# Moving the dt work of the next image behind the scan, and the softmax denominators through DRAM

## Chip, core and metric

The kernel runs on one core of a Trainium2 chip. The metric is the device time of one launch in microseconds (us). The names of the engines are those of the profile: PE (TensorE), DVE (VectorE), ACT (ScalarE), POOL (GpSimd), SP (SyncE, which issues nearly all DMAs here).

## What is computed

Sixteen images of 192 channels and 32x32 pixels pass through four layers, each fed with a group norm of its input and added to it:

```python
x = x + L0(_gn(x))   # attention: 6 heads of 32 channels, softmax over 1024 tokens
x = x + L1(_gn(x))   # selective scan in 4 directions, 16 states a channel
x = x + L2(_gn(x))   # depthwise 3x3, the 30 largest scores a channel as a mask
x = x + L3(_gn(x))   # chunked state space layer, 12 heads
# in L0
attn = jax.nn.softmax(attn, axis=-1)
out = jnp.einsum('bhnm,bhmd->bhnd', attn, v)
# in L1
dt = jax.nn.softplus(dts + dt_projs_bias)
dA = jnp.exp(dtt[..., None] * A)
h = h * dA + (dtt * ut)[..., None] * bt[:, :, None, :]
y = jnp.einsum('bkdn,bkn->bkd', h, ct)
```

## The kernel before

After the weights are loaded, a first block runs the **front** of image 0 alone. The front is L0 plus everything that L1's scan reads: the image load, a group norm, the q, k, v projections, the attention of three pairs of heads, the output projection, the next group norm, B, C and dt, and dt*u. It leaves B, C, dt, dt*u, the attention's result and its norm in DRAM. Then a loop over 16 images runs three stages for image b, with a barrier at each end: the **scan** (L1) of image b together with the front of image b+1, and then the **tail**, which is the end of L1, then L2 and L3 of image b.

The scan has 96 **steps**, each over 128 rows of 1024 positions. For each step ACT writes the decay to PSUM (`decay`, L1051, one PSUM buffer, so it waits for the scan before it), the state input dt*u*B is multiplied (`state_input`, L1161 on POOL or L1092 on DVE), DVE scans (L1116), POOL multiplies the state by C (L1177), and PE adds up four steps at a time (L949). `on_pool(i)` says which engine makes the input of step i; DVE makes 24 of the 96. The steps' dt and dt*u blocks are spread by SP from DRAM two and three blocks ahead (`spread_dt` L989, `spread_du` L994).

The front is written as 192 **half steps** (`hs`). Each engine's program takes two of them in each scan step, `hs = 2i` before step i's own instruction and `hs = 2i+1` behind it. What stands where is set by hand:

```python
        ROUGH = [16, 48, 80]
        MAX_ROWS = [49, 85, 121]
        UNITS = [(52, 2), (88, 2), (124, 1)]
        DT_AT = (163, 165, 167, 175, 177, 179)
        LN_AT = (171, 183)
        DT_END = (174, 175, 176, 186, 187, 188)
```

`ROUGH` are 32 score matmuls a pair (L618), each with a row maximum on DVE (L826). `UNITS` are 16 units a pair: scores (L643), exponentials on ACT (L769), the weighted sums of v with the denominators beside them (L655). Each eight units ACT copies the sums to `OC` (L761), DVE inverts the denominators in two pieces of 128x256 (L839) and multiplies them on (L844). `project_out` (L668) and the addition to the image (L806) follow, then the norm, `lowered` (L679), and for each of six dt units a matmul (L691), a linear part (ACT L788), a clamp (DVE L868), an exponential (ACT L792), a logarithm (ACT L797), a maximum (DVE L872) and dt*u (POOL L582).

In the tail PE sums the last products, DVE takes them (`taken`, L1107), centres (L1130), scales (L1136), adds (L1142). POOL clears the border of L2's image (L1217) and makes its taps (L1219). L2 and L3 follow.

## Time and profile before

| what | us |
|---|---|
| median of three runs | 13427.34 |
| lowest and highest of them | 13389.12, 13440.8 |
| the profiled execution's own time | 13412.41 |
| its span, first to last instruction | 13410.6 |
| busy: PE, DVE, ACT, POOL | 9473.3, 9534.0, 4473.4, 7993.7 |
| before the first scan | 516 |
| mean length of a pass of the loop, the rest over 16 | 806 |

No engine is busy for more than 71% of the span. The loop has stages with different limits, so the sections below read one pass of it, that from 5336 us on (its scan, then its tail). The time of a stage is what its slowest chain of waits takes. A group of rows of one line gives its count, its total and the mean of one; the idle time behind the bar is that of its engine just before it, with what ended it.

### The profile page before, as it was taken

The numbers are of one execution on the slowest core, as the hardware profiler recorded it, in microseconds if no ns is written. First come the engines' busy times: TensorE is split into PE (matmuls) and PEld (weight loads), VectorE is DVE, ScalarE is ACT, GpSimd is POOL, SyncE is SP. The second block draws the span as 40 slices with busy tenths as digits, with TensorE's granted clock in tenths as the row PEclk, the third lists the DMA queues.
The fourth block names the chain that finished last, engine by engine and source line by source line (L and its number), as shares of the span: only waits on it lengthen the run. The fifth ranks groups of instructions, "written<-read, shape, count | busy, mean of one in ns | idle before, by whom it ended". The sixth has DMA issues, their size and how long they took to land. (4 is left out here: it accounts for less than half of the span.)

```text
span 13410.6 us, 90003 instructions
## 1 busy us (share of the span) xinstructions
PE 9473.3 (71%) x27880; PEld 2792.7 (21%) x27880; DVE 9534.0 (71%) x8534; ACT 4473.4 (33%) x5488; POOL 7993.7 (60%) x3576
## 2 busy tenths in 40 slices
PE   7676767677676775767677676786767777676786
PEld 1112122121211212122121211212112121211212
DVE  2486877768777686877768777676777868777686
ACT  1342333423333242333423333242333423333242
POOL 0473856737476573756737566473756737566474
PEclk9676767677676776767677677777767777677777
...
GB/s 11 97 115 52 117 77 92 120 44 109 59 115 97 67 114 54 112 77 83 119 48 106 68 105 107 56 113 46 122 86 77 119 53 107 68 104 108 54 114 47
DMA packets 328560, 1151.86 MB, mean 86 GB/s; under 512 B 47647, under 2 KB 48911, under 8 KB 327935
## 3 DMA queue, kind: packets, MB, share of 16 engines
...
q0 software_dynamic: 1520, 0.78, 0.0%
...
## 5 line engine op out<-in xcount | busy, mean ns | idle before, releaser
L1177 POOL TENSOR_TENSOR arena<-arena 128x1024 f32<-128x1024 f32 x1536 | 3815.6, 2488 | 1320.1 <-DVE arena L1116 1314.0
L1116 DVE TENSOR_TENSOR_SCAN arena<-ps,arena 128x1024 f32<-128x1024 f32 x1536 | 3506.3, 2283 | 984.5 <-ACT ps L1051 800.7
L1161 POOL TENSOR_TENSOR arena<-arena 128x1024 f32<-128x1024 f32 x1152 | 2963.2, 2572 | 1171.3 <-issue 717.2
L949 PE MATMUL ps<-arena,sel_y 128*32 128x512 f32 x6144 | 2043.5, 805 | 1084.0 <-POOL arena L1177 1084.0
L1051 ACT ACTIVATE ps<-arena,v_na 128x1024 f32<-128x1024 f32 x1536 | 1719.2, 1119 | 2817.8 <-DVE arena L1116 2673.5
L826 DVE TENSOR_REDUCE arena<-ps 128x1 bf16<-128x512 f32 x1632 | 1109.0, 680 | 860.0 <-PE ps L618 858.8
L769 ACT ACTIVATE arena<-ps 128x512 f32<-128x512 f32 x1632 | 885.5, 595 | 2177.9 <-PE ps L643 2177.9
L618 PE MATMUL ps<-arena 32*128 32x512 bf16 x1632 | 793.0, 486 | 924.2 <-DVE arena L826 923.1
L643 PE MATMUL ps<-arena 33*128 33x512 f32 x3264 | 1234.2, 842 | 175.0 <-ACT arena L753 129.7
L655 PE MATMUL ps<-arena 128*64 128x512 f32 x3264 | 1178.2, 809 | 12.4 <-ACT arena L761 7.7
L1092 DVE TENSOR_TENSOR arena<-arena 128x1024 f32<-128x1024 f32 x384 | 1087.4, 2832 | 0.0
L949 PEld LDWEIGHTS ps<-arena,sel_y 128*32 128x32 f32 x6144 | 402.3, 136 | 2349.1 <-POOL arena L1177 1202.0
L396 PE MATMUL ps<-g_mv,c_group 128*128 128x3 f32 (+1 forms) x528 | 141.2, 363 | 998.9 <-DVE g_mv L353 998.9
L618 PEld LDWEIGHTS ps<-arena 32*128 32x128 bf16 x1632 | 155.5, 95 | 2269.2 <-DVE arena L826 1523.6
L1768 POOL MEMSET arena<- 128x4624 f32 x16 | 63.2, 3951 | 909.2 <-DVE X L1253 909.2
L1623 POOL TENSOR_SCALAR arena<-arena,v_mcw 128x640 f32<-128x640 f32 x144 | 164.3, 1144 | 701.4 <-ACT arena L1521 701.4
L1367 PE MATMUL ps<-XN,w_x 64*128 64x512 f32 (+3 forms) x512 | 508.2, 1126 | 36.6 <-DVE XN L378 36.6
L1613 DVE SCALAR_TENSOR_TENSOR arena<-arena,v_mcw 128x1024 f32<-128x1024 f32 (+1 forms) x384 | 456.9, 1190 | 13.1
L643 PEld LDWEIGHTS ps<-arena 33*128 33x128 f32 x3264 | 310.3, 233 | 684.0 <-ACT arena L769 313.6
...
L582 POOL TENSOR_TENSOR arena<-arena,XN 128x1024 f32<-128x1024 f32 x51 | 152.1, 2996 | 425.6 <-DVE arena L872 425.6
L839 DVE RECIPROCAL arena<-arena 128x256 f32<-128x256 f32 x204 | 353.4, 1733 | 73.6 <-ACT arena L761 73.6
...
## 6 DMA issues: line engine op xcount, KB each, us to landing
arena<-scan_dtu SPq DMA_DIRECT2D x770, 512.0 KB, 4.8
arena<-scan_dt SPq DMA_DIRECT2D x770, 512.0 KB, 6.0
arena<-scan_bc SPq DMA_DIRECT2D x260, 512.0 KB, 7.8
scan_dt<-arena SPq DMA_DIRECT2D x68, 512.0 KB, 3.4
scan_dtu<-arena SPq DMA_DIRECT2D x68, 512.0 KB, 2.7
...
XI<-in_x SPq DMA_DIRECT2D x17, 512.0 KB, 4.8
```

Of the source, the lines that this page charges most:

```text
L618: nc.tensor.matmul(bank(3), QR[at:at + DH, t, Q * j:Q * j + Q], KR[at:at + DH, t, HALF * m:HALF * m + HALF], start=True, stop=True).then_i ...
L643: nc.tensor.matmul(bank(e), KK[r, t, Q * j:Q * j + Q], QQ[r, t, HALF * m:HALF * m + HALF], start=True, stop=True).then_inc(a_st, 1)
L655: mm = nc.tensor.matmul(bank(2)[64 * e:64 * e + 64, :], V[:, j, 2 * t + e, :], PT[:, 2 * (u % 2) + e, :], start=(j == 0), stop=(j == 7))
L769: nc.scalar.activation(PT[:, 2 * (u % 2) + e, :], bank(e), ACT.Exp, scale=DH ** -0.5).then_inc(a_e, 1)
L826: nc.vector.reduce_max(MXH[:, i // 2, i % 2:i % 2 + 1], bank(3), AX.X).then_inc(a_m, 1)
L949: mm = nc.tensor.matmul(ps[3][32 * q:32 * q + 32, HALF * h:HALF * h + HALF], sel_y[:, r, :], step[:, i % NBUF, HALF * h:HALF * h + HALF], ...
L1051: nc.scalar.activation(ps[2][:], dtr[:, i // 2 % DTR, :], ACT.Exp, scale=v_na[:, at:at + 1]).then_inc(m_da, 1)
L1092: nc.vector.tensor_tensor(step[:, i % NBUF, :], dur[:, i // 2 % DUR, :], Bb[2 * (k // 2) + f], ALU.mult).then_inc(m_buv, 1)
L1116: nc.vector.tensor_tensor_scan(step[:, i % NBUF, o], ps[2][:, o], step[:, i % NBUF, o], 0.0, ALU.mult, ALU.add).then_inc(m_h, 1)
L1161: pool.tensor_tensor(step[:, i % NBUF, :], dur[:, i // 2 % DUR, :], Bb[2 * (k // 2) + f], ALU.mult).then_inc(m_bup, 1)
L1177: pool.tensor_tensor(step[:, i % NBUF, :], step[:, i % NBUF, :], Cb[2 * (k // 2) + f], ALU.mult).then_inc(m_hc, 1)
L1367: mm = nc.tensor.matmul(ps[p][0:n, half(h)], w[0:m, c, lo:lo + n], XN[0:m, c, half(h)], start=(c == 0), stop=(c == 1))
```

## The change

1. **dt.** The six logarithms, maxima and dt*u products leave the half steps. They become `setup_act`, `setup_dve` and `setup_pool`, called behind the scan's steps; DVE's are split around `taken(3)` and the centring, POOL's around `conv_pool`. Their stores (`setup_sp`) and the first blocks of the next scan follow there. The wait for all stores (`f_out`) moves from `conv_pool` to the start of L3.
2. **Softmax.** SP moves the unnormalised sums from `OC` to `OA` and the denominators to DRAM, reads those back as 128 rows of 16, DVE inverts these 16 columns, SP writes them to DRAM and spreads them over the heads' rows, and DVE multiplies `OA` once for heads 0 to 3 and once for heads 4 and 5. Each hand-over is a DMA and a wait.
3. **Image.** The image of the front after is loaded in the tail, no longer at the scan's start. X is used as scratch for the spread inverses and for B and C, so the attention's result is read back to X at step 93 and not at step 4.
4. **Order.** The half steps change (below), and `on_pool` gives DVE 16 inputs and not 24.

```diff
-        RD = area([HALF])
+        DEN = area([PAIRS, 2 * L // 128])
         OA = area([2, L])
-        PAIRS = HEADS // 2
+        RDB = X
+        XD = X
-        XD = area([2, L])
-        TT = area([3, L])
-        DT = area([4, L])
-        DU = area([3, L])
+        TT = area([6, L])
+        DT = area([6, L])
...
-        ROUGH = [16, 48, 80]
-        MAX_ROWS = [49, 85, 121]
-        UNITS = [(52, 2), (88, 2), (124, 1)]
-        DT_AT = (163, 165, 167, 175, 177, 179)
-        LN_AT = (171, 183)
-        DT_END = (174, 175, 176, 186, 187, 188)
+        ROUGH = [12, 46, 80]
+        MAX_ROWS = [45, 81, 117]
+        UNIT = [[48 + 2 * k for k in range(16)], [84 + 2 * k for k in range(16)], [120 + 3 * k // 2 for k in range(16)]]
+        DT_AT = (171, 173, 175, 177, 179, 181)
         def bank(i):
...
+                t, m = sums_at(hs - 1)
+                if t is not None:
+                    sp.wait_ge(a_oc, 2 * t + m + 1)
+                    for e in range(2):
+                        rows, c = rows_of_head(2 * t + e)
+                        sp.dma_start(OA[rows, c, HALF * m:HALF * m + HALF], OC[64 * e:64 * e + DH, :]).then_inc(a_u, 16)
+                    sp.dma_start(den_d[2 * t:2 * t + 2, HALF * m:HALF * m + HALF], OC[DH:128:64, :]).then_inc(a_u, 16)
+                for t in range(PAIRS):
+                    both = den_d[2 * t:2 * t + 2, :].rearrange("h (p f) -> (h p) f", p=64)
+                    if sums_at(hs - 3) == (t, 1):
+                        sp.wait_ge(a_u, 96 * (t + 1))
+                        sp.dma_start(DEN[:, t, :], both).then_inc(a_dl, 16)
+                    if sums_at(hs - 6) == (t, 1):
+                        sp.wait_ge(a_rd, t + 1)
+                        sp.dma_start(both, DEN[:, t, :]).then_inc(a_ds, 16)
+                    if sums_at(hs - 8) == (t, 1):
+                        sp.wait_ge(a_ds, 16 * (t + 1))
+                        if t == 0:
+                            sp.wait_ge(s_out, stored)
+                        for h in (2 * t, 2 * t + 1):
+                            rows, c = rows_of_head(h)
+                            sp.dma_start(RDB[rows, c, :], den_d[h:h + 1, :].to_broadcast([DH, L])).then_inc(a_rl, 16)
+                if hs == 159:
                     sp.wait_ge(a_x, 4)
                     for c, m in enumerate(CT):
...
+        def setup_sp(sp, image):
+            for u in range(6):
+                sp.wait_ge(m_dt, u + 1)
+                for rows, to in dt_rows(dt_d, image, u):
+                    sp.dma_start(to, DT[rows, u, :]).then_inc(m_wd, 16)
+            for u in range(6):
+                sp.wait_ge(m_du, u + 1)
+                for rows, to in dt_rows(du_d, image, u):
+                    sp.dma_start(to, TT[rows, u, :]).then_inc(m_wu, 16)
             sp.wait_ge(f_x, 64)
             sp.wait_ge(m_bw, 32)
+            sp.wait_ge(m_wd, 128)
+            sp.wait_ge(m_wu, 128)
+            sp.sem_inc(f_out, 1)
...
+        def setup_act(act):
+                act.wait_ge(m_e, u + 1)
+                nc.scalar.activation(DT[:, u, :], DT[:, u, :], ACT.Ln, bias=1.0).then_inc(m_ln, 1)
+        def setup_dve(dve, units):
+            for u in units:
+                dve.wait_ge(m_ln, u + 1)
+                nc.vector.tensor_tensor(DT[:, u, :], TT[:, u, :], DT[:, u, :], ALU.max).then_inc(m_dt, 1)
+        def setup_pool(pool, units):
+            for u in units:
+                pool.wait_ge(m_dt, u + 1)
+                if u == 3:
+                    pool.wait_ge(m_t, 2)
+                pool.tensor_tensor(TT[:, u, :], DT[:, u, :], source(u), ALU.mult).then_inc(m_du, 1)
...
-                for k in (2, 4, 5):
-                    t, m = sums_at(hs - k)
-                    if t is None:
-                        continue
-                    w = 2 * t + m
-                    if k < 5:
-                        dve.wait_ge(a_oc, w + 1)
-                        cols = slice(HALF // 4 * (k - 2), HALF // 4 * k)
-                        nc.vector.reciprocal(RD[:, cols], OC[:, cols]).then_inc(a_rd, 1)
-                    else:
-                        dve.wait_ge(a_rd, 2 * w + 2)
-                        for e in range(2):
-                            h, r = 2 * t + e, 64 * e
-                            nc.vector.tensor_tensor(OA[DH * (h % 4):DH * (h % 4) + DH, h // 4, HALF * m:HALF * m + HALF],
-                                                    OC[r:r + 32, :], RD[r + 32:r + 64, :], ALU.mult).then_inc(a_o, 1)
-                if hs == 143:
+                t, m = sums_at(hs - 5)
+                if m == 1:
+                    dve.wait_ge(a_dl, 16 * (t + 1))
+                    nc.vector.reciprocal(DEN[:, t, :], DEN[:, t, :]).then_inc(a_rd, 1)
+                t, m = sums_at(hs - 10)
+                if m == 1 and t >= 1:
+                    c, n = t - 1, CT[t - 1]
+                    dve.wait_ge(a_rl, 32 * (t + 1))
+                    dve.wait_ge(a_u, 96 * (t + 1))
+                    nc.vector.tensor_tensor(OA[0:n, c, :], OA[0:n, c, :], RDB[0:n, c, :], ALU.mult).then_inc(a_o, 1)
+                if hs == 157:
                     add(0)
...
-            return i % 4 != 1
+            return i % 6 != 1
...
-        def ahead(sp, image):
+        def ahead(sp, image, after):
+            sp.wait_ge(m_bw, 32)
             states(sp, image, 0, p_b)
+            outputs(sp, image, 0, p_c)
+            sp.wait_ge(f_x, 64)
+            load_image(sp, after)
+            setup_sp(sp, image)
...
-                if i == 4:
-                    sp.wait_ge(s_out, 32 * b + 1)
+                if i == 93:
+                    sp.wait_ge(m_dtp, 6)
...
+            setup_act(act)
...
+            setup_dve(dve, range(0, 4))
             taken(3)
...
+            setup_dve(dve, range(4, 6))
...
-            pool.wait_ge(f_out, 1)
...
                     scan_pool(pool, b, front_pool(pool))
+                    setup_pool(pool, range(0, 2))
                     conv_pool(pool)
+                    setup_pool(pool, range(2, 6))
                     mix_pool(pool)
```

In the order of instructions, DVE's part between the last row maximum and the addition of the attention to the image reads as follows before. The places are scan steps 62 to 79; L1116 is the scan, L1092 a state input, L839 and L844 the inversion and multiplication, L806 the addition.

```order
L839 RECIPROCAL arena<-arena 128x256
L1092 TENSOR_TENSOR arena<-arena 128x1024
L844 TENSOR_TENSOR arena<-arena 32x512 x2
L1116 SCALAR_TENSOR_TENSOR arena<-ps,arena 128x1024 x3
L839 RECIPROCAL arena<-arena 128x256
L806 SCALAR_TENSOR_TENSOR XI<-ps,v_pb,XI 128x512 x2
L342 BN_STATS g_st<-XI 128x6
L342 BN_STATS g_st<-XI 64x6
L1116 SCALAR_TENSOR_TENSOR arena<-ps,arena 128x1024
L839 RECIPROCAL arena<-arena 128x256
L1092 TENSOR_TENSOR arena<-arena 128x1024
L844 TENSOR_TENSOR arena<-arena 32x512 x2
```

With the change the same place reads so (L1155 is the scan, L1131 the input, L877 the inversion, L884 the multiplication, L847 the addition).

```order
L877 RECIPROCAL arena<-arena 128x16
L1155 SCALAR_TENSOR_TENSOR arena<-ps,arena 128x1024 x3
L884 TENSOR_TENSOR arena<-arena,X 64x1024
L1155 SCALAR_TENSOR_TENSOR arena<-ps,arena 128x1024
L847 SCALAR_TENSOR_TENSOR XI<-ps,v_pb,XI 128x512 x2
L1131 TENSOR_TENSOR arena<-arena 128x1024
L847 SCALAR_TENSOR_TENSOR XI<-ps,v_pb,XI 128x512 x2
L344 BN_STATS g_st<-XI 128x6
```

The two additions stood two scans apart (the other one follows behind the rows shown); now there is one scan between the multiplication that they wait for and the first of them, and none between the two.

DVE's end of the scan reads so with the change (L619 is the maximum, L1146 `taken(3)`, L1170 the centring, L1177 the scaling); before, the rows of L619 stood between the steps.

```order
L1155 SCALAR_TENSOR_TENSOR arena<-ps,arena 128x1024 x4
L619 TENSOR_TENSOR arena<-arena 128x1024 x4
L1146 TENSOR_TENSOR arena<-arena,ps 64x1024
L1170 TENSOR_TENSOR arena<-arena,ps 128x512
L1170 TENSOR_TENSOR arena<-arena,ps 64x512
L1170 TENSOR_TENSOR arena<-arena,ps 128x512
L1170 TENSOR_TENSOR arena<-arena,ps 64x512
L619 TENSOR_TENSOR arena<-arena 128x1024 x2
L1177 TENSOR_TENSOR arena<-arena 128x512
```

POOL's end of the scan before (L1177 is the product, L582 dt*u, L1217 and L1219 the preparation of L2):

```order
L582 TENSOR_TENSOR arena<-arena 128x1024 x2
L1177 TENSOR_TENSOR arena<-arena 128x1024
L582 TENSOR_TENSOR arena<-arena 128x1024
L1177 TENSOR_TENSOR arena<-arena 128x1024
L1217 MEMSET arena 128x2312
```

And with the change (L1218 is the product, L627 dt*u, L1257 and L1259 the preparation):

```order
L1218 TENSOR_TENSOR arena<-arena 128x1024 x3
L627 TENSOR_TENSOR arena<-arena,XN 128x1024 x2
L1257 MEMSET arena 128x2312
L1259 ISA
L1259 TENSOR_SCALAR arena<-c_ident,v_cw 128x128 x9
L627 TENSOR_TENSOR arena<-arena,XN 128x1024
L627 TENSOR_TENSOR arena<-arena 128x1024 x3
```

All six dt*u products now stand behind the last product of the scan, two ahead of the preparation of L2 and four behind it.

## Rows read from the trace of the kernel before

**Rows 1.** The page: the span.
```profile
span 13410.6 us, 90003 instructions
```

**Rows 2.** Windows: stretch, its length, busy us (x instructions), PE clock, DMA share, GB/s.
```profile
5336.00:5892.00 556.00, 382.01 (x1064) 91.82 (x1064) 445.62 (x295) 207.49 (x253) 431.95 (x175) 0.71 0.46 120
5892.00:5956.00 64.00, 27.93 (x60) 11.74 (x60) 51.04 (x71) 14.44 (x18) 6.74 (x11) 0.72 0.23 51
5956.00:6142.00 186.00, 155.81 (x576) 64.51 (x576) 105.31 (x157) 48.63 (x60) 53.45 (x35) 0.74 0.01 4
```

**Rows 3.** Windows of the scan line L1116 alone (its busy us and count).
```profile
5336.00:5381.00 45.00, 18.54 (x9) 0.65 0.81 200
5381.00:5473.00 92.00, 36.21 (x16) 0.71 0.38 95
5473.00:5663.00 190.00, 82.16 (x36) 0.78 0.49 122
5663.00:5740.00 77.00, 27.42 (x12) 0.80 0.33 82
5740.00:5813.00 73.00, 29.69 (x13) 0.59 0.41 115
5813.00:5892.00 79.00, 25.12 (x11) 0.60 0.46 138
```

**Rows 4.** Groups by line, 5336 to 5892.
```profile
L1177 POOL TENSOR_TENSOR arena<-arena 128x1024 f32<-128x1024 f32 x96 | 237.5, 2478 | 88.9 <-DVE arena L1116 88.5
L1161 POOL TENSOR_TENSOR arena<-arena 128x1024 f32<-128x1024 f32 x72 | 183.7, 2551 | 75.6 <-issue 47.5 <-PE ps L949 28.1
L1092 DVE TENSOR_TENSOR arena<-arena 128x1024 f32<-128x1024 f32 x24 | 77.9, 3244 | 0.0
L839 DVE RECIPROCAL arena<-arena 128x256 f32<-128x256 f32 x12 | 20.8, 1733 | 0.0
L844 DVE TENSOR_TENSOR arena<-arena 32x512 f32<-32x512 f32 x12 | 17.3, 1443 | 0.4
L872 DVE TENSOR_TENSOR arena<-arena 128x1024 f32<-128x1024 f32 x6 | 16.8, 2828 | 0.0
L582 POOL TENSOR_TENSOR arena<-arena,XN 128x1024 f32<-128x1024 f32 x3 | 8.9, 2981 | 0.0
L582 POOL TENSOR_TENSOR arena<-arena 128x1024 f32<-128x1024 f32 x3 | 7.9, 2661 | 0.0
```

**Rows 5.** Line L1092, same stretch: duration in ns, min/median/max.
```profile
L1092 DVE TENSOR_TENSOR arena<-arena x24: 1191/2542/10453, 5338.3 to 5855.3; 128x1024 f32<-128x1024 f32 x24
```

**Rows 6.** Timeline of ACT, start of the next scan.
```profile
6170.28 1.12 ACT L1051 ACTIVATE ps<-arena,v_na 128x1024 f32<-128x1024 f32 x1 [7.38 <-DMA arena<-scan_dt]
```

**Rows 7.** Timeline of PE, DVE, ACT: second projection, its addition, last copy of B, C.
```profile
5749.85 8.09 PE L668 MATMUL ps<-arena,w_p 128*128 128x512 f32 x8 [5.58 <-DVE arena L844]
5757.97 0.75 DVE L806 SCALAR_TENSOR_TENSOR XI<-ps,v_pb,XI 128x512 f32<-128x512 f32 x1 [1.61 <-PE ps L668]
5794.13 0.59 ACT L781 ACTIVATE arena<-ps 76x512 f32<-76x512 f32 x1 [1.65 <-PE ps L679]
```

**Rows 8.** Timeline of POOL and DVE, end of the scan and start of the tail.
```profile
5872.38 5.62 POOL L582 TENSOR_TENSOR arena<-arena 128x1024 f32<-128x1024 f32 x2
5882.55 2.33 POOL L1177 TENSOR_TENSOR arena<-arena 128x1024 f32<-128x1024 f32 x1
5892.39 2.02 POOL L1217 MEMSET arena<- 128x2312 f32 x1 [7.50 <-DVE arena L1107]
5891.06 1.21 DVE L1107 TENSOR_TENSOR arena<-arena,ps 64x1024 f32<-64x1024 f32 x1 [11.77 <-PE ps L949]
5903.59 2.49 DVE L1136 TENSOR_TENSOR arena<-arena 128x512 f32<-128x512 f32 x4 [5.60 <-ACT arena L1072]
```

**Rows 9.** DMAs: KB each, median us from issue to landing; then one line's min/median/max.
```profile
arena<-scan_dt SPq DMA_DIRECT2D x770, 512.0 KB, 6.0
scan_dtu<-arena SPq DMA_DIRECT2D x68, 512.0 KB, 2.7
DMA to landing us min/median/max: 4.2/6.0/12.9
```

218 lines of the change are left out of this document (99 added, 119 removed).

## Prediction

> **What bounds the kernel now.** I first read the span and cut one pass of the loop into stages. The scan takes 556 of 806 us up to the sums' end, the rest 250 [rows 1, 2]. In the scan DVE is busy for 446 us, POOL for 432, PE for 382: no engine fills it. Then the windows of the scan line, which give the pace: they hold 8 (and the start of the ninth), 16, 36, 12, 13 and 11 steps, at 5.3 to 5.8 us each in the first three and 6.4, 5.6 and 7.2 in the last three, where two units a step, the norm and the dt work stand [rows 3]. Last the groups by line, for what each engine does in a step. POOL has a product of 2.48 and, in three steps of four, an input of 2.55: 4.4 us a step. It waits 88.5 us for scans, so it isn't the bound yet, but it is next. DVE's own scan takes 2.3 us; all else on DVE stands in front of a scan, and a scan that is late holds ACT and POOL as well. So DVE's other work is what the scan's length answers to, with PE's waits beside it, and POOL's 4.4 us is the floor.
>
> **The change, by engine.** DVE loses in the scan 12 inversions (20.8), 12 multiplications (17.3), 6 maxima (16.8), and 8 of 24 inputs at 3.24 (26.0): 81 us [rows 4]. It gains two multiplications of 128x1024 with two SBUF operands. The trace has none of these; the nearest row is the maximum L872, the same shape, at 2.8, so 6 us, with L1092's least and longest, 1.2 and 10.5, as bounds [rows 4, 5]. The inversion of 16 columns has no row; 1/16 of L839's 1.73 below and the whole of it above, three times, is 0.3 to 5; I take 1. Net: -74 us. POOL loses six products dt*u (16.8) and gains 8 inputs (20.4): no relief, and its steady step goes from 4.4 to 2.48 + 5/6 of 2.55 = 4.6 us [rows 4]. PE's work is the same. I now go through the six stretches of [rows 3].
>
> *Start, 45 us.* The fifth decay waits 7.38 us for its dt block [rows 6]. The DMAs run at 200 GB/s here [rows 3], and of what stands ahead of that block 1 MB of image goes: 5 us. Front work beside it is hidden. **-5.**
>
> *Steps 8 to 23, 92 us.* Two inputs fewer on DVE, 6.5 us. **-6.**
>
> *Steps 24 to 59, 190 us.* DVE loses three inputs, six inversions and three pairs of multiplications: 9.7 + 10.4 + 8.7 = 29 us. The floor is 36 x 4.6 = 166, so 24 at most can come; nothing at the least, if PE's and DVE's hand-overs keep the pace. Scores, sums and row maxima are untouched and the step pace is already 5.3; I take a little under the middle. **-11** (0 to -24).
>
> *Steps 60 to 71, 77 us.* One input, five inversions and two pairs go (18 us), one multiplication comes (3). The third pair's 16 units, two in each step before, take three steps for four. Floor 55. **-11** (0 to -22).
>
> *Steps 72 to 84, 73 us.* Steps 72 to 77 hold only the scan and the DMA round trip: 6 x 4.6 + 2 = 30. Then the projection. Its two halves were two scans apart, and each took 8.09 us of PE at the granted 0.59, near the lower level; DVE waited 1.6 [rows 3, 7]. Now PE can't start before DVE's last multiplication, DVE does one scan, and both additions stand ahead of the next: 2 x 8.1 + 2 = 18 us for one step in place of 4.6. At the higher level the halves would cost about half, so 10 us is the lower bound. From the second addition to the last copy of B and C it was 5794.7 - 5758.7 = 36 us [rows 7], a chain of short steps that isn't shortened. 30 + 18 + 36 = 84 (76 to 88). **+11.** Here the change gives back what it earned two stretches earlier.
>
> *Steps 85 to 95 and the last sums, 79 us.* Eleven steps at the floor are 51; from the last scan's end to DVE taking the sums it is some 12 us, DVE's wait before L1107 [rows 8]. Three products dt*u stood between the last three products of the scan, 8 us [rows 8], and go behind them. 63, and 1 for the maxima below. **-15.**
>
> Sum of the scan: -5 - 6 - 11 - 11 + 11 - 15 = -37 us.
>
> *Tail.* Six logarithms on ACT start right behind the last decay, and ACT is idle until the squares. Four maxima fall into DVE's 11.77 us of waiting ahead of L1107, two into the 5.60 ahead of L1136 [rows 8]. Alone a maximum takes 1.2, as L1092 does at its shortest, but both engines read two SBUF operands: the same operation took up to 10.45 while POOL worked [rows 5]. Without that, all six cost nothing. With it, POOL's last product may wait behind maxima (1.2 each, two of them), and the scaling L1136 behind one of POOL's four later products (2.7). POOL was idle for 7.5 us before L1217 [rows 8], which hides its first two. I take **+4** over what stands in the scan; if the cover is gone it is +17, DVE's 16.8 again [rows 4]. The stores land in 2.7 us [rows 9], some 45 us ahead of L3, where they are now waited for. The image's load and the first blocks fall in the tail, with DMA share 0.01 [rows 2].
>
> The Trainium skill bears on this: "SBUF — State Buffer", section "SBUF: two separate sides", has DVE with two SBUF inputs and a reading GpSimd operation exclude each other for the whole instruction. By that rule each of six maxima can wait out a POOL product, 6 x 2.5 = 15 us, and the change would come near the +17 case; the rows agree in kind, 1.2 against 10.45.
>
> *Before the first scan.* The round trip of DMAs has nothing beside it, and six products stand behind each other: two landings of 2.7 to 6.0, and three products of 2.7 [rows 4, 9]. **+14**, once.
>
> Sum: 16 x (-37 + 4) + 14 = -514 us. The profiled execution's own time was 13412.4 (its span and 1.8), 15 under the median of the runs; 13412 - 514 = 12898. I say 12900.
>
> **Rivals.**
>
> *The scan falls to POOL's floor.* In steps 24 to 71 all 24 and 22 us come, and the projection runs at the higher clock (8 less). That is 24 + 22 - 22 + 8 = 32 us a pass more: 12900 - 512 = 12390. For it: POOL waits 88.5 us for scans [rows 4]. Against: PE is a second coupling, and its clock was 0.80 in a stretch where it was wanted most.
>
> *The moved work is paid in the tail.* +17 in place of +4: 13 x 16 = 208 more, 13110. For it: the contention above. Against: 17 us of DVE waiting to fall into.
>
> *PE's and ACT's hand-overs keep the pace.* Nothing comes in steps 8 to 71: 28 us a pass less, 12900 + 448 = 13350. For it: DVE's idle time before row maxima and scans; against: the input of 10.45 us stood alone in its step.
>
> *The hand-overs of the softmax stall SP, and it is slower.* SP takes its waits in order. In a pass there are three round trips, with two landings each that SP waits for, and five that DVE waits for: eleven, each issued about one step (4.6 us) ahead. If SP stands, it doesn't spread the next dt and du blocks either. A landing took 6.0 in the median for a dt block and 12.9 at the longest [rows 9]. At 6.0 it is 1.4 us each, part of it hidden by the blocks' own lead; from 4.6 + 33 / 11 = 7.6 us a landing the gain is gone; at 12.9, 11 x 8.3 = 91 us a pass less the 33, 13412 + 930 = 14340, an upper bound. I would expect some 13650. Against: these DMAs are small, and stores landed in 2.7.
>
> *The change does nothing:* DVE hidden behind POOL throughout. The rows exclude it, since POOL waits for DVE.
>
> **Numbers.** Chances: forecast (12650 to 13050) 0.42, floor 0.22, tail 0.14, hand-overs 0.12, SP stalls 0.10. Of the hand-overs' 0.12 half lies within 0.5% of the median (13360 to 13494). Half a per cent, 67 us, is about what a measurement of this kernel tells from no change. Faster: 0.42 + 0.22 + 0.14 + 0.06 = 0.84; same 0.07; slower 0.09. The range leaves out the lower half of the floor case and the stalls: 12480 to 13300. The forecast's own range is 12650 to 13050.
>
> **What would show it.** Right: the scan stretch near 519 us and not 556; steps 85 to 95 at about 4.6; POOL busy for over 80% of the scan; a hole of 12 to 14 us of DVE before the projection's additions, once a pass; DVE's total down by some 1100 us; the tail from the sums to L2 within 5 us of before. Wrong: ACT's decays waiting for dt blocks in mid-scan, DVE's inversions or multiplications waiting for DMAs for over 3 us each, or L1136's and L1142's successors stretched beyond POOL's products.

## The result, and the profile after

The changed kernel takes 13375.05 us (median of 5 runs, 13371.35 to 13379.39), the kernel before, run beside it, 13433.69 (5 runs, 13389.12 to 13440.8). The ratio is 0.9956, interval 0.9941 to 0.9971: 59 us, where 514 were forecast. The work left DVE as forecast; the time did not follow it. One execution of a kernel can be about 1% longer than its others on the same chip: in the second and fourth group below the kernel before took 13256 to 13325 us in 17 of 21 runs and 13392 to 13433 in the other four, in all other groups 13367 to 13466.

The page of the changed kernel: span, busy time of each engine, and the costliest groups of instructions.

```profile
span 13376.2 us, 90071 instructions
## 1 busy us (share of the span) xinstructions
PE 9633.9 (72%) x27880; PEld 2835.2 (21%) x27880; DVE 8823.0 (66%) x8083; ACT 4369.6 (33%) x5422; POOL 8119.6 (61%) x3704
...
L1218 POOL TENSOR_TENSOR arena<-arena 128x1024 f32<-128x1024 f32 x1536 | 3806.0, 2480 | 986.2 <-DVE arena L1155 983.7
L1155 DVE TENSOR_TENSOR_SCAN arena<-ps,arena 128x1024 f32<-128x1024 f32 x1536 | 3506.8, 2283 | 941.3 <-ACT ps L1089 901.7
L1202 POOL TENSOR_TENSOR arena<-arena 128x1024 f32<-128x1024 f32 x1280 | 3118.7, 2436 | 1428.1 <-issue 716.3
...
L869 DVE TENSOR_REDUCE arena<-ps 128x1 bf16<-128x512 f32 x1632 | 1116.3, 684 | 1250.2 <-PE ps L668 1247.9
L1131 DVE TENSOR_TENSOR arena<-arena 128x1024 f32<-128x1024 f32 x256 | 612.8, 2394 | 0.0
```

DVE's total fell by 711 us (9534.0 before), where the prediction named some 1100. Some 230 us of the difference is other work of DVE that stayed the same and took longer, the norms' operations on 128x2 and the normalisation among it; and the maxima, forecast at 1.2 us each, take 244.7 us in all where they took 231.8. Waits took the place of much of what did leave: ahead of the row maxima (L869; L826 in the kernel before) it now stands idle for 1250.2 us, where the page of before has 860.0. This is the first thing to see: relief of an engine that shows up in good part as more waiting of the same engine.

The scan of the pass of [rows 2, 3], first the line L1155 alone in six stretches (length, DVE's busy us and count, granted clock of TensorE, DMA share, GB/s), cut at the scans 0, 8, 24, 60, 72 and 85 and at the end of the sums; then the whole of it.

```profile
5342.50:5401.70 59.20, 18.28 (x8) 0.65 0.45 121
5401.70:5480.30 78.60, 36.48 (x16) 0.72 0.43 111
5480.30:5666.50 186.20, 82.17 (x36) 0.76 0.52 128
5666.50:5730.50 64.00, 27.46 (x13) 0.86 0.43 107
5730.50:5816.30 85.80, 29.64 (x14) 0.63 0.37 97
5816.30:5880.90 64.60, 25.11 (x11) 0.63 0.41 109
```
```profile
5342.50:5880.90 538.40, 386.55 (x1064) 93.04 (x1064) 386.93 (x264) 202.37 (x250) 429.52 (x178) 0.72 0.45 115
```

DVE is busy for 387 us of this scan, 59 less than in [rows 2], and the stretch is 18 us shorter. One pass has its chances, so I read the same stretches in all 16 passes, from the starts of the scans. This table is what the rest goes by: mean us of a stretch, "tail" from the end of the last scan to the first scan of the next pass, "first" the start of the very first scan. (The tail has 15 such stretches.) (The last stretch ends here with the last scan, so that the last sums stand in the tail.)

| kernel | 0-7 | 8-23 | 24-59 | 60-71 | 72-84 | 85-95 | tail | first |
|---|---|---|---|---|---|---|---|---|
| before | 44.9 | 86.3 | 192.8 | 77.5 | 72.6 | 63.7 | 268.3 | 517.1 |
| changed | 59.5 | 78.6 | 185.4 | 62.5 | 85.3 | 55.4 | 276.5 | 527.3 |
| e1, 4 later | 46.7 | 83.9 | 183.4 | 59.8 | 87.1 | 49.8 | 275.1 | 529.5 |
| e5, 2 later | 53.7 | 81.3 | 188.4 | 62.7 | 79.3 | 46.6 | 275.1 | 525.8 |
| e6, 6 later | 45.0 | 92.2 | 185.3 | 61.1 | 89.8 | 48.4 | 274.5 | 528.3 |
| e7, 24 inputs | 56.5 | 77.4 | 180.7 | 61.1 | 89.1 | 48.2 | 274.1 | 527.7 |
| e8, products later | 58.3 | 78.9 | 185.5 | 62.3 | 85.2 | 52.3 | 273.2 | 523.7 |
| e9, before, 16 inputs | 46.2 | 84.7 | 199.4 | 73.6 | 77.0 | 59.7 | 270.5 | 516.2 |
| e10, denominators | 59.4 | 78.9 | 189.8 | 65.0 | 71.7 | 55.2 | 276.8 | 514.4 |
| e16, changed again | 59.7 | 78.9 | 185.3 | 62.3 | 85.6 | 53.7 | 277.2 | 528.6 |
| e17 (as e11) | 48.0 | 83.4 | 180.4 | 61.2 | 80.6 | 51.6 | 272.3 | 528.0 |
| e12 | 46.7 | 84.3 | 189.6 | 64.8 | 72.0 | 51.9 | 271.9 | 511.8 |
| e18 | 57.8 | 82.6 | 187.2 | 65.6 | 70.5 | 48.1 | 274.1 | 513.0 |

In the changed kernel the scan is 11.1 us shorter (526.7 for 537.8), the tail 8.2 longer, the first scan 10.2 later: 16 x -11.1 + 16 x 8.2 + 10.2 = -36, and the spans differ by 34.

**The start, +14.6 us.** Timeline of PE, ACT and DVE in the changed kernel at the start of that pass (start us, length us, engine, line; in brackets the idle time before it and its releaser).

```profile
5346.30 4.35 DVE L355 TENSOR_TENSOR g_mv<-g_mv 128x2 f32<-128x2 f32 x1
5361.14 6.04 DVE L380 TENSOR_SCALAR XN<-XI,g_t 128x512 f32<-128x512 f32 x4
...
5366.32 8.09 PE L643 MATMUL ps<-XN,w_q 128*128 128x512 f32 x8 [13.47 <-DVE XN L380]
5374.33 8.08 PE L643 MATMUL ps<-XN,w_k 128*128 128x512 f32 x8
...
5370.53 0.58 ACT L786 ACTIVATE arena<-ps 128x512 f32<-128x512 f32 x1
5374.44 0.60 ACT L786 ACTIVATE arena<-ps 128x512 f32<-128x512 f32 x1 [3.33 <-PE ps L643]
5374.93 1.11 ACT L1089 ACTIVATE ps<-arena,v_na 128x1024 f32<-128x1024 f32 x1
...
5376.15 2.29 DVE L1155 TENSOR_TENSOR_SCAN arena<-ps,arena 128x1024 f32<-128x1024 f32 x1 [3.16 <-ACT ps L1089]
...
5384.25 2.29 DVE L1155 TENSOR_TENSOR_SCAN arena<-ps,arena 128x1024 f32<-128x1024 f32 x1 [5.81 <-ACT ps L1089]
```

The projections of q and k stand four half steps earlier. PE comes to them from 13.5 us of idling and runs the first sixteen at a granted 0.50, 1 us each; ACT's copies wait for PE, the decay behind a copy waits with it (ACT works in order), and the scan waits for the decay. Slow projections alone are not new: in the kernel before the first sixteen, with eight matmuls of the sums among them, take 15.1 to 16.7 us at a granted 0.60 to 0.67 in fourteen passes (11.3 in the other two, the pass of the rows being one). In the changed kernel they take 16.1 us in all passes with no sums among them.

The work ahead of the projections is longer too. L355 is an operation on 128x2 that takes 0.16 us in the tail, where POOL stands still, and L380 normalises the image, 1.91 us for four there. Over the passes the four small operations and L380 take 14.6 us beside POOL in the changed kernel, 6.6 in the one before. In e1 below they still take 13.1, with the start nearly as short as before, so how much of the 14.6 they make is not told.

**The tail, +8.2 us.** PE's matmuls of the mean and the variance (eight each) in the changed kernel, then DVE's timeline around them; the windows of those matmuls in the changed kernel and in the one before (PE, PEld, DVE, ACT and POOL busy, clock, DMA share, GB/s).

```profile
5881.12 16.07 PE L1001 MATMUL ps<-arena,c_mean 128*128 128x512 f32 x16 [4.00 <-DVE arena L1146]
...
5867.94 11.91 DVE L619 TENSOR_TENSOR arena<-arena 128x1024 f32<-128x1024 f32 x4
5879.77 1.20 DVE L1146 TENSOR_TENSOR arena<-arena,ps 64x1024 f32<-64x1024 f32 x1
...
5890.42 2.74 DVE L619 TENSOR_TENSOR arena<-arena 128x1024 f32<-128x1024 f32 x2
5899.89 2.49 DVE L1177 TENSOR_TENSOR arena<-arena 128x512 f32<-128x512 f32 x4 [6.73 <-ACT arena L1111]
```
```profile
5881.10:5897.30 16.20, 16.07 (x16) 4.00 (x16) 5.22 (x6) 3.19 (x6) 14.98 (x14) 0.50 0.82 271
```
```profile
5892.42:5900.90 8.48, 8.47 (x16) 2.34 (x16) 2.56 (x4) 4.41 (x6) 5.14 (x10) 1.00 1.02 229
```

The same sixteen matmuls take 16.1 us at the lower level of the clock (0.50, 1.2 GHz) in fifteen of the sixteen passes (15.0 in the other), and took 8.5 at the upper (1.00, 2.4 GHz) in all sixteen before. Here PE had waited 4.00 us for L1146 (2.80 to 4.04 over the passes), where the kernel before has 1.42, because DVE took the last sums only behind its maxima. Behind the last scan the taking itself is no later than before (11.4 us in the mean, 11.6 before), since PE's sums are ready sooner; and the scaling L1177 takes 2.49 us in both. So nearly all of the 8.2 us is mean and variance, 16.0 for 8.5 in the mean.

The four maxima took 11.91 us and the two later ones 2.74: 1.21 us the shortest, 3.37 the median of the four, and POOL's product 3.3 beside one where it takes 2.35. The Trainium skill ("SBUF — State Buffer", section "SBUF: two separate sides") has a DVE operation with two SBUF inputs and a GpSimd operation that reads SBUF exclude each other for the whole instruction; by that rule the trace agrees, 11.91 for 4 against 2.74 for 2.

**Steps 72 to 84, +12.7 us.** DVE's timeline from the last denominators to the first scan behind the projection, with PE's row.

```profile
5750.87 0.25 DVE L877 RECIPROCAL arena<-arena 128x16 f32<-128x16 f32 x1 [4.07 <-DMA arena<-softmax_denominators]
...
5763.61 2.74 DVE L884 TENSOR_TENSOR arena<-arena,X 64x1024 f32<-64x1024 f32 x1 [3.14 <-DMA X<-softmax_denominators]
5766.28 2.27 DVE L1155 TENSOR_TENSOR_SCAN arena<-ps,arena 128x1024 f32<-128x1024 f32 x1
5770.24 0.75 DVE L847 SCALAR_TENSOR_TENSOR XI<-ps,v_pb,XI 128x512 f32<-128x512 f32 x1 [1.69 <-PE ps L718]
5774.25 0.75 DVE L847 SCALAR_TENSOR_TENSOR XI<-ps,v_pb,XI 128x512 f32<-128x512 f32 x1 [3.26 <-PE ps L718]
...
5784.12 2.27 DVE L1155 TENSOR_TENSOR_SCAN arena<-ps,arena 128x1024 f32<-128x1024 f32 x1
...
5766.40 15.82 PE L718 MATMUL ps<-arena,w_p 128*128 128x512 f32 x16 [4.96 <-DVE arena L884]
```

Each landing is waited for (4.07, 3.14 us), then PE's sixteen matmuls take 15.82 us and all four additions wait for them: one step of 17.84 us. In the kernel before only the second half of the projection took 8.09 us; the first had no wait ahead of it:

```profile
5732.46 4.29 PE L668 MATMUL ps<-arena,w_p 128*128 128x512 f32 x8
```

### The profile page after: what moved, and what is told of

Same layout as the page of the kernel before. It is cut to its first block and busy times, and to the rows that moved or that the text cites. A ratio compares the mean times of both kernels' runs of the same rounds, so it can differ in the third digit from the quotient of the medians.

```text
span 13376.2 us, 90071 instructions
## 1 busy us (share of the span) xinstructions
PE 9633.9 (72%) x27880; PEld 2835.2 (21%) x27880; DVE 8823.0 (66%) x8083; ACT 4369.6 (33%) x5422; POOL 8119.6 (61%) x3704
## 5 line engine op out<-in xcount | busy, mean ns | idle before, releaser
L1218 POOL TENSOR_TENSOR arena<-arena 128x1024 f32<-128x1024 f32 x1536 | 3806.0, 2480 | 986.2 <-DVE arena L1155 983.7
L1155 DVE TENSOR_TENSOR_SCAN arena<-ps,arena 128x1024 f32<-128x1024 f32 x1536 | 3506.8, 2283 | 941.3 <-ACT ps L1089 901.7
L1202 POOL TENSOR_TENSOR arena<-arena 128x1024 f32<-128x1024 f32 x1280 | 3118.7, 2436 | 1428.1 <-issue 716.3
L980 PE MATMUL ps<-arena,sel_y 128*32 128x512 f32 x6144 | 1994.8, 788 | 659.3 <-POOL arena L1218 659.3
L869 DVE TENSOR_REDUCE arena<-ps 128x1 bf16<-128x512 f32 x1632 | 1116.3, 684 | 1250.2 <-PE ps L668 1247.9
L693 PE MATMUL ps<-arena 33*128 33x512 f32 x3264 | 1189.5, 813 | 259.1 <-ACT arena L817 161.5
L705 PE MATMUL ps<-arena 128*64 128x512 f32 x3264 | 1130.9, 779 | 11.2 <-ACT arena L809 7.7
L1131 DVE TENSOR_TENSOR arena<-arena 128x1024 f32<-128x1024 f32 x256 | 612.8, 2394 | 0.0
L1654 DVE SCALAR_TENSOR_TENSOR arena<-arena,v_mcw 128x1024 f32<-128x1024 f32 (+1 forms) x384 | 457.0, 1190 | 13.1
L643 PE MATMUL ps<-XN,w_q 64*128 64x512 f32 (+1 forms) x408 | 294.8, 835 | 226.8 <-DVE XN L380 226.8
L627 POOL TENSOR_TENSOR arena<-arena,XN 128x1024 f32<-128x1024 f32 x51 | 152.7, 3007 | 452.5 <-DVE arena L619 452.5
```

Of the source, the lines that this page charges most:

```text
L693: nc.tensor.matmul(bank(e), KK[r, t, Q * j:Q * j + Q], QQ[r, t, HALF * m:HALF * m + HALF], start=True, stop=True).then_inc(a_st, 1)
L705: mm = nc.tensor.matmul(bank(2)[64 * e:64 * e + 64, :], V[:, j, 2 * t + e, :], PT[:, 2 * (u % 2) + e, :], start=(j == 0), stop=(j == 7))
L869: nc.vector.reduce_max(MXH[:, i // 2, i % 2:i % 2 + 1], bank(3), AX.X).then_inc(a_m, 1)
L980: mm = nc.tensor.matmul(ps[3][32 * q:32 * q + 32, HALF * h:HALF * h + HALF], sel_y[:, r, :], step[:, i % NBUF, HALF * h:HALF * h + HALF], ...
L1131: nc.vector.tensor_tensor(step[:, i % NBUF, :], dur[:, i // 2 % DUR, :], Bb[2 * (k // 2) + f], ALU.mult).then_inc(m_buv, 1)
L1155: nc.vector.tensor_tensor_scan(step[:, i % NBUF, o], ps[2][:, o], step[:, i % NBUF, o], 0.0, ALU.mult, ALU.add).then_inc(m_h, 1)
```

## The experiments

Kernels of one group ran on one chip beside the kernel before; ratios are to that. Between groups the kernel before itself took from 13278 to 13436 us. The changed kernel, run again (e16), gave 0.9969, and e13 and e18, which should differ by little, 0.9726 and 0.976. So ratios of medians of different groups tell differences from about 0.5% on, those of one group finer ones, and a single run (e3 to e6) can be off by 1%. "Half steps later" means that the front's generators count from -4 (or -2, -6), each operation keeping its order.

**First group: e1 to e4** (before: 13406.43 us).

e1:
```
-            for hs in range(HS):          # front_sp, front_pe, front_act, front_dve
+            for hs in range(-4, HS - 4):
```


> The changed kernel with every half step of the front four later, so that the front starts at half step 4 as it did before the change; nothing else differs. Theory A (the early front is paid in the scan's start: ACT waits for projections at TensorE's lower clock, with the next decay queued behind): the first eight steps go from 59.5 us back to 45 to 48, and most of it stays, -10 to -14 us a pass, 13375 - 160 to 220 = 13155 to 13215. Theory B (the front's start only shifts the same waits, since the projections come later in the scan as slow as before): steps 8 to 24 take what the first eight give back, 13375 within 40.

Measured: 13099.55, ratio 0.978 (0.9763 to 0.9796). Better than either expectation. The scan is 16.1 us shorter. The start gives 12.8 (59.5 to 46.7 in the table), of which steps 8 to 23 take 5.3 back; 8.3 us a pass more come in steps 60 to 71 and 85 to 95, which no reason of mine had named, and steps 72 to 84 lose 1.8. ACT's timeline in e1 shows the start: within the first eight steps one copy waits for slow matmuls ahead of a decay, where it was three copies and two decays. The next decay waits as well and makes the scan behind it wait 6.42 us, but this one belongs to steps 8 to 23.

```profile
5291.00 0.58 ACT L786 ACTIVATE arena<-ps 128x512 f32<-128x512 f32 x1
5294.92 0.60 ACT L786 ACTIVATE arena<-ps 128x512 f32<-128x512 f32 x1 [3.34 <-PE ps L643]
5295.41 1.11 ACT L1089 ACTIVATE ps<-arena,v_na 128x1024 f32<-128x1024 f32 x1
```

e2, the four maxima behind the taking of the sums:
```
-            setup_dve(dve, range(0, 4))
             taken(3)
+            setup_dve(dve, range(0, 4))
```


> The changed kernel with the first four maxima of dt behind the taking of the last sums and not ahead of it. Theory A (the maxima, held up by POOL's products through the port, delay the taking, TensorE's gap grows from 1.4 to 4.0 us and the mean and variance matmuls run at the lower clock): these go from 16.1 to 8.5 us, the last scan to the next first scan from 276.8 to 268 to 271, 13375 - 90 to 140 = 13235 to 13285. Theory B (the clock is lower for another reason, and the maxima fill a wait): the matmuls stay at 16.1, the centring is later by the four maxima, 5 to 8 us a pass, 13375 + 80 to 130.

Measured: 13429.65, ratio 1.0016 (1.0001 to 1.0031), outside both theories. The sums are taken 2.4 us earlier and PE's wait is back at 1.42, so the mean's eight matmuls take 4.3 us. But then the maxima stand ahead of the centring: PE waits 6.4 us for it, and the variance's eight take 8.1, 18.7 us from first to last in every pass. The place of the change is the better one.

e3, three matmuls of filler (results unused) between the last sums and the mean:
```
             pe.wait_ge(m_lin, 6)
+            for _ in range(3):
+                nc.tensor.matmul(ps[1][:, 0:DI], c_mean[:], w_z[:, 0, :], start=True, stop=True)
```


> The changed kernel with three matmuls of 128x384 that compute nothing used, between the last sums and the mean (TensorE's gap of 4.0 us there); the maxima stay where they are. If the gap is what lowers the clock: mean and variance at 8.5 us and not 16.1, tail shorter by 5 to 8 us, about 13375 - 100 = 13275. If the clock is lower for another reason (what TensorE did before the gap): 16.1 stays, and the tail is 0 to 1 us longer, 13375 to 13390.

Measured, one run: 13344.65, a ratio of 0.9954, which is not told apart from the changed kernel's 0.9956; its span is 33 us shorter. Its rows, against the 16.07 and 2.49 above:

```profile
5868.28 8.50 PE L1003 MATMUL ps<-arena,c_mean 128*128 128x512 f32 x16 [1.35 <-DVE arena L1148]
...
5879.48 7.83 DVE L1179 TENSOR_TENSOR arena<-arena 128x512 f32<-128x512 f32 x4 [3.33 <-ACT arena L1113]
```

Fourteen passes have 8.5, two 14.4 to 14.6. So the clock is what made them slow, and what PE did before they start decides. Of the 7.6 us, 4 arrive in the tail (273 for 277). The rest goes into the scaling: in the fourteen fast passes L1179 starts early enough to meet POOL's later products and takes 6.8 or 7.8 us, in the two slow ones 2.5. This is the contention that the prediction had priced; the slow mean had hidden it.

e4, eight such matmuls ahead of the projections:
```
+                if hs == 6:
+                    for _ in range(8):
+                        nc.tensor.matmul(ps[1][:, HALF:HALF + DI], c_mean[:], w_z[:, 0, :], start=True, stop=True)
                 if 6 <= hs < 18:
```


> The changed kernel with eight matmuls of 128x384 that compute nothing used, in TensorE's wait of 13.5 us for the norm ahead of the first projections. If the cost of the early front is TensorE's lower clock in the first projections (8.1 us for eight passes): these take 4.3, the first eight steps go from 59.5 to 50 to 53 us, about 13375 - 120 = 13255. If it is the order of the work (norm, projections and row maxima pressed into fewer steps): 57 to 60 us stay, 13375 within 30.

Measured, one run: 13347.65. All of it comes once, ahead of the first scan (527.3 to 500.4); in the passes the first sixteen projections still take 8.08 for eight and steps 0 to 7 still 59.9. In the scan the filler runs at once and PE then idles for the normalised image as before, so the experiment did not change what it was to change there. The clock's share in the start stays untested.

**Second group: e5 to e8** (before: 13300.81).

e5 and e6, as e1 with 2 and 6:


> All the front's half steps come 2 later (e1 had them 4 later, 13099.55 us; the changed kernel 13375.05). Theory A, the first eight steps pay for the normalisation and projections that meet the unsettled start of the scan, and the cost falls steadily as they move back: 13200 to 13270, with steps 0 to 7 at 50 to 56 us in the mean (59.5 in the changed kernel, 46.7 in e1). Theory C, what counts is one alignment of the front with the scan's rhythm, which is hit or missed: the time lies outside those bounds, near 13375 or near 13100, and stages other than the first carry the difference.

> All the front's half steps come 6 later. Theory A: the first eight steps are at 43 to 46 us, the gain is nearly used up, 13050 to 13110. Theory D, the end of the front now meets the last steps of the scan, which have no slack: steps 85 to 95 rise from e1's 49.8 to 57 or more, and the time is 13150 to 13250. Theory C (one alignment) allows anything from 13000 to 13375.

Measured, one run each: 13118.56 (0.9863) and 13266.61 (0.9974), both outside theory A. The start behaves as a cost that falls steadily: 59.5, 53.7, 46.7, 45.0 us at 0, 2, 4, 6 half steps. The time doesn't: at 6, steps 8 to 23 take 92.2, and steps 72 to 84 89.8, while steps 85 to 95 are at 48.4, so that theory D fails too. In e5 steps 72 to 84 take 79.3, and steps 85 to 95 46.6. So theory A holds for the first stretch alone; that the others answer to where the front's pieces fall in the scan's rhythm of batches is a guess. Whether 2 or 4 later is better isn't told: the scan takes 512.1 and 510.6 us in the two traces, and e5 has a single run.

e7:
```
-            return i % 6 != 1     # on_pool(i)
+            return i % 4 != 1
```


> The changed kernel with every fourth state input on DVE again, 24 a pass, in place of every sixth, 16 a pass (8 multiplications L1131 move back from POOL to DVE). Theory A, DVE sets the pace of the scan, and the inputs' move is where part of the 7.7 + 7.4 + 15.0 us of steps 8 to 71 came from: 8 x 1.2 to 2.6 us come back, +10 to +21 us a pass, 13535 to 13710. Theory B, the hand-overs between DVE, POOL and PE set it, and DVE has room for the eight: within 0.5% of the changed kernel's 13375. Theory C, POOL sets the pace since the change, and 8 x 2.4 us fewer on it help: 13070 to 13300.

Measured: 13118.88, 0.9864 (0.9843 to 0.9884); 1.0% under e8 of the same chip. The time lies in theory C's bounds. The groups of L1131 and L869 on its page:

```profile
L869 DVE TENSOR_REDUCE arena<-ps 128x1 bf16<-128x512 f32 x1632 | 1115.8, 684 | 1080.1 <-PE ps L668 1079.8
L1131 DVE TENSOR_TENSOR arena<-arena 128x1024 f32<-128x1024 f32 x384 | 804.0, 2094 | 0.0
```

DVE does 191 us more of inputs, but its total is only 112 more (8934.7): its other work got some 80 us shorter. It waits 170 us less for row scores, and the kernel is faster.

e8, `pool.wait_ge(m_dt, max(u + 1, 4))` ahead of the products:


> In the tail POOL's first product dt*u waits until four of the six maxima of DVE are done, where it followed the first; nothing else differs. Theory A, the four maxima take 11.91 us in place of 4 x 1.2 because POOL's products read the same memory beside them: they take 5 to 8 us behind the last multiplication by C, DVE takes the last channels' sums at 9.2 us behind the last scan in place of 11.8, the mean's matmuls begin 2.6 us earlier, and the time is 13375 - 16 x 2.6 = 13335. Theory B, POOL has no slack there (its memset and the convolution's diagonals follow the first two products): what DVE gains POOL gives back, 13365 to 13420. If the maxima still take 11 us, the contention is not with the products.

Measured: 13252.72, 0.9966 (0.9952 to 0.9979): no gain over the changed kernel's 0.9956 and 0.9969. Its timeline of DVE and POOL:

```profile
5818.37 9.03 DVE L619 TENSOR_TENSOR arena<-arena 128x1024 f32<-128x1024 f32 x4
...
5816.10 7.95 POOL L1218 TENSOR_TENSOR arena<-arena 128x1024 f32<-128x1024 f32 x3
```

The maxima now collide with POOL's last multiplications by C instead (7.95 us for three) and still take 9. The matmuls of mean and variance took 8.5 us in all sixteen passes, behind a wait of 1.42. But the scaling now meets the products that were held back and takes 8.5 to 9.5 us, 2.49 before, which eats most of it. The table of e8 has the tail 4 us shorter than e16's (273.2 for 277.2), but they ran in different groups, and the ratios don't show it: this stays open.

**Third group: e9 to e11** (before: 13412.52).

e9, the kernel before with `i % 6`:


> The kernel before with one line of the change: every sixth state input on DVE in place of every fourth, so that 8 multiplications a pass move from DVE to POOL. Theory A, as the prediction's sum had it (DVE's own work is what the scan's length answers to): 8 x 3.24 us less on DVE, of which 10 to 26 us a pass show, ratio 0.969 to 0.988. Theory C, as e7 suggests, POOL's row of products sets the pace wherever the scan runs free: 5 to 12 us a pass are lost, ratio 1.006 to 1.014. Theory B, neither: within 0.5%.

Measured: 13486.97, 1.0052 (1.0039 to 1.0065). Slower, between theory B's bounds and C's, and nothing of A. On its page, and of DVE's two-operand work (the multiplications by the inverse L844 and the maxima L872) the groups in e9 and then in the kernel before:

```profile
L826 DVE TENSOR_REDUCE arena<-ps 128x1 bf16<-128x512 f32 x1632 | 1112.0, 681 | 1090.4 <-PE ps L618 1088.8
L1092 DVE TENSOR_TENSOR arena<-arena 128x1024 f32<-128x1024 f32 x256 | 562.3, 2197 | 0.0
```
```profile
L844 DVE TENSOR_TENSOR arena<-arena 32x512 f32<-32x512 f32 x204 | 430.0, 2108 | 6.5
L872 DVE TENSOR_TENSOR arena<-arena 128x1024 f32<-128x1024 f32 x102 | 342.0, 3380 | 7.1 <-ACT arena L797 7.0
```
```profile
L844 DVE TENSOR_TENSOR arena<-arena 32x512 f32<-32x512 f32 x204 | 284.6, 1395 | 6.4
L872 DVE TENSOR_TENSOR arena<-arena 128x1024 f32<-128x1024 f32 x102 | 231.8, 2300 | 7.1 <-ACT arena L797 7.0
```

The inputs of DVE fell from 1087 to 562 us, but its total only from 9534.0 to 9356.9: of the 525 us, 348 came back, nearly all of it as longer durations of the same other work, 256 in the two groups shown. A further 230 us of waiting for PE ahead of row maxima was added (858.8 before). Steps 24 to 59 got 6.6 us longer.

e10, the code of before for the denominators in the changed kernel (two reciprocals of 128x256 and two multiplications of 32x512 for each half unit, `a_o` in place of `a_u`, no DMA; the projection waits for `10 + 2 * m` again):


> The changed kernel with the softmax denominators inverted on DVE as before (12 reciprocals of 128x256 and 12 multiplications of 32x512 a pass, no trip through DRAM); inputs, tail, early image and half steps stay changed. Theory A, steps 24 to 71 got 22 us a pass shorter because these left DVE: they get 15 to 25 us longer again, less some 5 to 8 us where DVE no longer waits for the spread denominators ahead of the projection: +10 to +18 us a pass, ratio to before 1.007 to 1.018 (the changed kernel: 0.9956). Theory B, DVE had room for them: within 0.4% of the changed kernel, ratio 0.992 to 1.000, and what shortened steps 24 to 71 was the new places of the softmax units.

Measured: 13246.4, 0.9865 (0.9832 to 0.9898). Neither theory holds: it is faster. Steps 24 to 71 get 6.9 us longer, and steps 72 to 84 13.6 shorter, the first scan 13.0 earlier. PE and DVE at the projection in e10:

```profile
5721.51 8.50 PE L696 MATMUL ps<-arena,w_p 128*128 128x512 f32 x16
...
5721.68 2.29 DVE L1137 TENSOR_TENSOR_SCAN arena<-ps,arena 128x1024 f32<-128x1024 f32 x1 [1.31 <-ACT ps L1071]
5723.89 0.73 DVE L825 SCALAR_TENSOR_TENSOR XI<-ps,v_pb,XI 128x512 f32<-128x512 f32 x1
...
5731.92 2.26 DVE L1137 TENSOR_TENSOR_SCAN arena<-ps,arena 128x1024 f32<-128x1024 f32 x1
```

The same sixteen matmuls take 8.50 us in place of 15.82, the step 10.2 in place of 17.8. They wait for nothing here, where PE had idled 4.96 us.

e11, e1 + e7 + e3:


> The changed kernel with the front 4 half steps later (e1, ratio 0.978), every fourth input on DVE (e7, 0.8 to 0.9% under the changed kernel on its chip) and three matmuls of filler before the mean (e3, 30 us). Theory A, the three have separate causes and add up: 0.978 - 0.009 - 0.002 = 0.967, bounds 0.964 to 0.970. Theory C, e1 and e7 gained largely in the same steps (85 to 95: 49.8 and 48.2 us against the changed kernel's 55.4), so that no more than half of e7's gain is left: 0.970 to 0.978.

Measured: 12954.28, 0.9679 (0.9632 to 0.9726): theory A's value, with an interval that reaches into C's; e17 narrows it. They add up, within what the ratios tell.

**e12, e11 + e10** (before: 13436.16).


> e11 (front 4 half steps later, every fourth input on DVE, filler before the mean; ratio 0.9679) and the softmax denominators inverted on DVE again (e10, 0.0091 under the changed kernel). Theory A, the DRAM trip costs a stall of its own before the projection, which the other three edits do not touch (e11 still has a step of 18.1 us there, steps 72 to 84 take 80.6): that step goes, steps 72 to 84 take 68 to 73 us, and the ratio is 0.957 to 0.963. Theory B, with 24 inputs and the inversions DVE is now full, and steps 24 to 71 grow by more than e10's 6.9 us: 0.963 to 0.972.

Measured: 13008.57, 0.968 (0.9663 to 0.9697), in theory B's bounds. Steps 72 to 84 fall to 72.0 as theory A had it, and steps 24 to 71 grow by 13 us (against e17) as B had it. At these half steps the two sides of the exchange cancel.

**Fourth group: e13 to e15** (before: 13278.4).


> The changed kernel with every fourth input on DVE (e7 alone 0.9864) and the denominators inverted on DVE (e10 alone 0.9865); the changed kernel has 0.9956. Theory A, the two costs have separate places (a stall before the projection; POOL's row of products) and add up: 0.977 to 0.980. Theory B, each alone is a gain only because DVE has room for one of them, and with both DVE's own work sets the scan's length, as the prediction had it: 0.986 to 0.997, steps 24 to 71 at 257 us or more (e10 254.8, e7 241.8).

> The front 4 half steps later and the filler before the mean, with 16 inputs on DVE and the denominators through DRAM, as in the changed kernel. Against e11 (0.9679) it tells what every fourth input is worth there. Theory A (POOL's row sets the pace): 0.974 to 0.978, so the inputs' return is worth 0.6 to 1.0%. Theory C (e1 and e7 gain in the same steps): 0.968 to 0.972.

> The front 4 half steps later, the filler, 16 inputs on DVE and the denominators on DVE. With e11 (24 inputs, DRAM, 0.9679), e12 (24, DVE, 0.9680) and e14 (16, DRAM) it fills a table of two by two. Theory B (DVE has room for one of the two): about e11 and e12, 0.964 to 0.970. Theory A (the two add up): as much above e12 as e14 is above e11, 0.974 to 0.978.

Measured: 12906.85, 0.9726 (0.971 to 0.9743); 12991.4, 0.9789 (0.9773 to 0.9805); 13007.21, 0.9806 (0.9789 to 0.9823). (The trace of e13 is of an execution of 13092.64 us and isn't used.) All three lie outside every theory's bounds: e13 is better than A, so that B falls there, and e14 and e15 are a little worse than A. Both tables:

| | denominators through DRAM | on DVE |
|---|---|---|
| 16 inputs on DVE | 0.9956, 0.9969 (changed) | 0.9865 (e10) |
| 24 inputs | 0.9864 (e7) | 0.9726 (e13), 0.976 with filler (e18) |
| 4 later, filler: 16 | 0.9789 (e14) | 0.9806 (e15) |
| 4 later, filler: 24 | 0.9679, 0.9676 (e11, e17) | 0.968 (e12) |

The filler of e3 shows in no ratio: e14 is at 0.9789 with it and e1 at 0.978 without, e18 at 0.976 and e13 at 0.9726. The inputs' return is worth 0.9 to 1.4% in all four comparisons, most of them between groups, and 1.0% in the one within a group (e7 and e8). The denominators' return is worth 0.9 to 1.4% at the changed kernel's half steps and nothing 4 later (e14 and e15 ran on one chip).

**Fifth group: e16 to e18** (before: 13410.46).


> The changed kernel once more, nothing edited, on the chip of the next two: the kernel before took 13278 to 13436 us on the chips of these calls, and this tells whether ratios from different chips may be set side by side. If they may: 0.994 to 0.997. If the two kernels answer differently to a chip: outside it, and ratios of different calls that lie within that of each other tell nothing.

> e11 once more (front 4 half steps later, every fourth input on DVE, filler before the mean; 0.9679, interval 0.9632 to 0.9726), beside e16 and e18. Theory C, one alignment: 0.964 to 0.972 again, since the alignment is the program's and not the chip's.

> e13 (inputs and denominators on DVE again, the changed kernel's half steps; 0.9726) with the filler before the mean. In e13's trace most of the mean's matmuls take 14.2 to 16.1 us, with the filler they should all take 8.5, which was worth 30 us in e3: 0.9726 - 0.0023 = 0.970, bounds 0.967 to 0.973, and level with e17. Theory B, DVE is full with both, would have shown in e13 as more than 0.986, and falls; what stays of it is that e12 and e15 gain nothing from the denominators' return.

Measured: 13365.27 (0.9969, 0.9954 to 0.9983); 12966.5 (0.9676, 0.9648 to 0.9704); 13093.5 (0.976, 0.9732 to 0.9788). e18 misses by 0.3%, though the filler did its work (8.5 us in fifteen passes of sixteen). The best versions found are e11, run again as e17, and e12, level with it: e17 is 3.2% under the kernel before and 3.0% under the changed one.

## Why the prediction was wrong

It named the right pieces, and its rule for turning them into time was wrong. "DVE's other work is what the scan's length answers to" is the step that failed. In the pass of the rows DVE lost 59 us of its scan's work (74 forecast), and over the passes the scan got 11.1 us shorter (37 forecast); where the inputs alone left DVE (e9), the kernel got slower. By stretch the largest miss is the start, 19.6 of the 30 us a pass that separate forecast and measurement, and there a second step failed, the hidden front.

- **Start, -5 forecast, +14.6 measured.** "Front work beside it is hidden" failed. The early image did go out of the way of the blocks, but norm and projections moved into the first steps, and ACT, in order, holds the decays behind its copies. Moving the front back by 4 half steps gave 12.8 of it back, 7.5 when steps 8 to 23 are counted in (e1). How much of it the low clock makes is open (e4 didn't reach it), and so is how much the norm's longer operations beside POOL make.
- **Steps 8 to 23, -6; measured -7.7.** The size is right and the reason isn't: with all inputs back on DVE (e7) they take 77.4, no longer.
- **Steps 24 to 59, -11; measured -7.4.** e10 puts 4.4 to the inversions and multiplications, for 19 us that left DVE; the inputs work the other way (e7: 180.7 for 185.4).
- **Steps 60 to 71, -11; measured -15.0.** The inversions make 2.5 of it (e10). With inputs and inversions both back on DVE, 11.9 remain (e18 against before): by elimination the third pair's units, now two in three half steps, make most of that; the prediction had named them and not priced them.
- **Steps 72 to 84, +11; measured +12.7.** Right for the step of the projection: 17.84 us against the 18 forecast. The prediction misread what it had been before: it gave each half 8.09 us, and the first had taken 4.29, at the upper clock. e10 takes it away. What the prediction missed is what it has to be weighed against: the trip through DRAM earns 6.9 and costs 13.6 a pass, and 13.0 once.
- **Steps 85 to 95 and last sums, -15; measured -8.3** up to the last scan. With the 8 inputs back on DVE the stretch is at 48.2 (e7), 15.5 under before, the forecast's size; but with 16 inputs and the front 2 half steps later it is at 46.6 (e5). So the room that the three products dt*u leave is there, and the added inputs or the alignment of the dt work take half of it, which of them isn't told apart.
- **Tail, +4; measured +8.2** from the last scan's end. The maxima and products do hold each other up, but neither the taking of the sums (11.4 us behind the last scan, 11.6 before) nor the scaling (2.49 in both) came later by it. Nearly all is mean and variance, 16.1 for 8.5, on which the sum had no term. e3 gives 4 back, and there the scaling pays the contention that was priced.
- **Before the first scan, +14; measured +10.3**, and -13.0 in e10. So the round trip alone makes 13.0, more than the 5 to 12 us of its two landings, and the three products, forecast at 8, don't show: the sum is near by luck.

Of the parts of the change the inputs are the plainest error. They were counted at 3.24 us of DVE each, as a gain. They cost: +0.5% in the kernel before (e9), 1% in the changed one (e7). The sum of the rest says it too: the changed kernel without the trip and without the inputs' move (e13, and e18 with the filler) is 2.4 to 2.7% faster than before. So the new places of the units, the early image and the dt work's move to the tail are together worth about 2.5%, and the two other parts give back some four fifths of it.

Of the rivals, "hand-overs keep the pace" came nearest (13350), and its reason is borne out for DVE: its relief turned into waiting for PE (860 to 1250 us, above; 859 to 1089 in e9). That it came near in time is luck: it had nothing coming in steps 8 to 71, where 30.1 us came, and start, projection and tail gave 35.5 back.

Why eight more inputs of 2.4 us on POOL lengthen the scan has two answers, and no run parts them. One is measured in its size: DVE's other work takes longer beside a busier POOL, by up to 348 us in e9. The other is argued and not shown: POOL works in order, its input for two steps ahead stands in front of a finished scan's multiplication, and the sums and buffers wait for that.

Of the signs that the prediction gave, the scan's 519 us (538), DVE's 1100 less (711) and the tail within 5 us (8.2) failed. POOL busy for over 80% of the scan is nearly there (430 of 538), and tells nothing for the forecast, as it was 432 of 556 before. A sign of its being wrong came true: DVE's inversion and multiplication waited 4.07 and 3.14 us for their DMAs.
